# Four stages in one kernel: where weights are prepared, factors computed and inputs loaded

## The edit

- Setup issues only the loads that attention0 needs and two of the eight loads of x; it also computes the statistics and factors of the first four tiles and scales `wq` and `wkv`. The other six loads of x and the weights of moe and attention1 are issued in attention0, behind the key copies of the second sample.
- The factors take nine steps in place of thirteen, by another polynomial. At a stage's end they are computed for all tiles but the last ones, and for the last ones in the stage behind.
- moe's weights are transposed in the last step of attention0 and copied by ScalarE into their own place. attention1's products are made in the last step of moe. The MLP's weights are halved in eleven pieces in moe's loop and transposed in the first steps of attention1.

```diff
 def ln_scales(dve, c, s_ln, at, tiles):
...
-    for turn in range(3):
-        dve.tensor_tensor(tmp, rs, rs, ALU.mult).then_inc(s_ln, 1)
-        dve.wait_ge(s_ln, at + 3 * turn + 5)
-        dve.tensor_tensor(tmp, tmp, half, ALU.mult).then_inc(s_ln, 1)
-        dve.wait_ge(s_ln, at + 3 * turn + 6)
-        dve.scalar_tensor_tensor(rs, tmp, 1.5, rs, ALU.add, ALU.mult).then_inc(s_ln, 1)
-        dve.wait_ge(s_ln, at + 3 * turn + 7)
+    dve.scalar_tensor_tensor(b, a, -10.0 / 3.0, a, ALU.add, ALU.mult).then_inc(s_ln, 1)
+    dve.wait_ge(s_ln, at + 5)
+    dve.scalar_tensor_tensor(r, b, 5.0, r, ALU.add, ALU.mult).then_inc(s_ln, 1)
...
-LN_STEPS = 13
+LN_STEPS = 9
@@ setup, sync
-            for k in range(X_LOADS):
-                sp.dma_start(c.x[:, k * TC:(k + 1) * TC, :], x_dram[:, k * TC:(k + 1) * TC, :]).then_inc(c.s_x[k], 16)
-                if k < len(loads):
-                    loads[k](sp)
+            load_x(sp, c, ins, 0)
+            attention0_load(sp, weights, ins)
+            load_x(sp, c, ins, 1)
@@ setup, scalar
+            act.wait_ge(weights.s_loaded, 16 * ATTENTION0_LOADS)
+            for key in ("wq", "wkv"):
+                act.activation(weights[key][:, :], weights[key][:, :], ACT.Copy, scale=weights["nw"][:, 0:1]).then_inc(s_prep, 1)
@@ setup, vector: statistics and ln_scales of the first 2 * TT tiles, taken out of attention0
+            ln_scales(dve, c, s_in, 3, first)
@@ attention0, sync
                 sp.dma_start(k2[k][DH:P, :, :], k1[k][0:DH, :, :]).then_inc(s_k2, 16)
+                if n == 1:
+                    later(sp)
@@ attention0, tensor
                 if 0 <= n - 1 < B:
                     pe_weighted_values(pe, n - 1, 6)
+                if n == B:
+                    for m in range(3):
+                        pe_turn_following(pe, m)
...
                     pe_out_project(pe, n - 1)
+                if n == B:
+                    for m in range(3, 6):
+                        pe_turn_following(pe, m)
...
                     pe_out_back(pe, n - 1)
+                if n == B:
+                    pe_turn_following(pe, 6)
@@ attention0, vector
                     dve_outputs(dve, n - 1, 7)
+                if n == B:
+                    dve.wait_ge(s_st, ADD_STEPS * (B - 1))
+                    ln_scales(dve, c, s_ls, 0, slice(0, TILES - TT))
...
-            dve.wait_ge(s_st, 4 * B)
-            ln_scales(dve, c, s_in, 3 + LN_STEPS, slice(0, TILES))
+            dve.wait_ge(s_st, ADD_STEPS * B)
+def moe_turn(pe, c, w, m, bank):
+    blocks = moe_blocks(w, m)
+    if blocks is None:
+        return pe.transpose(bank[:, 0:E], w["gn"][:, :], c.id32[0:E, 0:E])
+    for at in range(0, blocks.shape[1], P):
+        last = pe.transpose(bank[:, at:at + P], blocks[:, at:at + P], c.id32[:, :])
+    return last
@@ moe, tensor, behind the last pe_down
+                if n == RUNS:
+                    pe.wait_ge(following.s_loaded, 16 * ATTENTION1_LOADS)
+                    pe.wait_ge(s_r, IT * RUNS)
+                    attention1_turn(pe, c, following, pU[0]).then_inc(s_pT, 1)
@@ moe, tensor, behind pe_back
+                if n == RUNS:
+                    pe.wait_ge(s_pd, 1)
+                    attention1_multiply(pe, following, products, pU[1]).then_inc(s_pm, 1)
@@ moe, vector, behind dve_weigh 9
+                if n == RUNS:
+                    dve.wait_ge(s_st, ADD_STEPS * (RUNS - 1))
+                    ln_scales(dve, c, s_ln, LN_STEPS, slice(0, TILES - T4))
@@ moe, vector, at the end of the step
+                if n == 1:
+                    ln_scales(dve, c, s_ln, 0, slice(TILES - TT, TILES))
@@ moe, scalar, behind act_gate
+                if n == RUNS:
+                    act.wait_ge(s_pT, 1)
+                    attention1_take_turned(act, products, pU[0]).then_inc(s_pd, 1)
+                    act.wait_ge(s_pm, 1)
+                    act.wait_ge(s_pz, 2)
+                    attention1_take(act, products, pU[1])
...
+                if 3 <= n < 3 + MLP_HALVES:
+                    halve(act, n - 3)
@@ moe, gpsimd: in front of the four small tiles that vector waits for
+            gp.memset(products['wq'][:, :, :], 0.0).then_inc(s_pz, 1)
+            gp.memset(products['wk'][:, :, :], 0.0).then_inc(s_pz, 1)
...
+            attention1_spread(gp, following, products)
+def attention1_take(act, products, bank):
+    HD = H1 * DC
+    wq, wk, wv = (products[key] for key in ("wq", "wk", "wv"))
+    act.activation(wq[:, :, 0:DC], bank[:, 0:HD].rearrange("p (h d) -> p h d", d=DC), ACT.Copy)
+    act.activation(wk[:, :, 0:DC], bank[:, HD:2 * HD].rearrange("p (h d) -> p h d", d=DC), ACT.Copy)
+    act.activation(wv[:, :], bank[:, 2 * HD:3 * HD], ACT.Copy)
+    for b in range(4):
+        act.activation(wq[:, :, DC + b:DC + 4 * DR:4],
+                       bank[:, 3 * HD:3 * HD + H1 * DR].rearrange("p (h d) -> p h d", d=DR), ACT.Copy)
@@ attention1, tensor, in front of the loop
+            for m in range(2):
+                pe_turn_following(pe, m)
@@ attention1, tensor, behind pe_front; parts 4 and 5 follow in step -1
+                if n == -2:
+                    for m in range(2, 4):
+                        pe_turn_following(pe, m)
@@ attention1, vector, behind dve_front; parts 4 and 5 follow in step -1
+                if n < 0:
+                    for m in range(2):
+                        dve_take_following(dve, 2 * (n + 2) + m)
@@ attention1, vector, behind dve_take_heads 2
+                if n == 2:
+                    ln_scales(dve, c, s_ln, 0, slice(TILES - 2 * TT, TILES))
+                if n == B + 1:
+                    dve.wait_ge(s_st, ADD_STEPS * (B - 1))
+                    ln_scales(dve, c, s_ln, LN_STEPS, slice(0, TILES - TT))
                 if 0 <= n - 2 < B:
                     dve_measure(dve, n - 2, 2)
                     dve_measure(dve, n - 2, 3)
@@ attention1, scalar
-            ahead(act)
@@ mlp, vector
+            dve_front(dve, 0)
...
+                if n == 2:
+                    ln_scales(dve, c, s_ln, 0, slice(TILES - TT, TILES))
@@ build
+        def later(sp):
+            for k in range(2, X_LOADS):
+                load_x(sp, c, ins, k)
+            moe_load(sp, w1, ins)
+            attention1_load(sp, w2, ins)
```

More of the change, by code:

```diff
@@ L51, in __getitem__, with tensors @@
         return self.tensors[key]
+def tensors(nc, ctx, name, dt=F32, **shapes):
+    return {key: ctx.enter_context(nc.sbuf_tensor(f"{name}_{key}", list(shape), dt)) for key, shape in shapes.items()}
 X_LOADS = 8
@@ L129, in measure, with load_x, setup @@
     last.then_inc(s_st, 1)
-def setup(nc, c, ins, loads):
+def load_x(sp, c, ins, k):
+    tiles = slice(k * TILES // X_LOADS, (k + 1) * TILES // X_LOADS)
+    sp.dma_start(c.x[:, tiles, :], ins["L0_attn_tokens"].rearrange("b (t p) d -> p (b t) d", p=P)[:, tiles, :]).then_inc(c.s_x[k], 16)
+def setup(nc, c, ins, weights):
     with ExitStack() as ctx:
@@ L204, in _ @@
             dve.tensor_copy(cT[:, :, :].rearrange("p l b -> p (l b)"), psc[:, 0:2 * B]).then_inc(s_cTs, 1)
+            first = slice(0, 2 * TT)
+            dve.wait_ge(c.s_x[0], 16)
+            for t in range(2 * TT):
+                last = dve.bn_stats(c.stat[:, t, :], c.x[:, t, :])
+            last.then_inc(s_in, 1)
+            dve.wait_ge(s_in, 1)
+            for t in range(2 * TT):
+                last = dve.bn_aggr(c.agg[:, t, :], c.stat[:, t, :])
+            last.then_inc(s_in, 1)
+            dve.wait_ge(s_in, 2)
+            dve.tensor_copy(c.mv[:, first, :], c.agg[:, :, :]).then_inc(s_in, 1)
+            dve.wait_ge(s_in, 3)
+            ln_scales(dve, c, s_in, 3, first)
             dve.wait_ge(s_mod, 1)
@@ L252, in sem @@
             return ctx.enter_context(nc.semaphore('a_' + name))
-        wq, wkv, wo, nw, gam, gk = (weights[key] for key in ('wq', 'wkv', 'wo', 'nw', 'gam', 'gk'))
+        wq, wkv, wo, gam, gk = (weights[key] for key in ('wq', 'wkv', 'wo', 'gam', 'gk'))
         QK = QW + KW
@@ L661, in _ @@
         def _(dve):
[L662 to L674, removed]
             for n in range(-3, B + 1):
@@ L812, in _ @@
         def _(act):
-            act.wait_ge(weights.s_loaded, 16 * ATTENTION0_LOADS)
-            for w in (wq, wkv):
-                act.activation(w[:, :], w[:, :], ACT.Copy, scale=nw[:, 0:1]).then_inc(s_prep, 1)
             for n in range(-3, B + 1):
+                if n == B:
+                    for m in range(3):
+                        act_take_following(act, m)
                 if 0 <= n + 2 < B:
@@ L851, in _ @@
                     act_gate(act, n - 1)
+                if n == B:
+                    for m in range(3, MOE_TURNS):
+                        act_take_following(act, m)
                 if 0 <= n < B:
@@ L930, in moe_load, with moe_blocks, moe_turned, moe @@
     sp.dma_start(w["bias"][:, :], ins["L0_ffn_bias_e"].partition_broadcast(P)).then_inc(w.s_loaded, 16)
-def moe(nc, c, weights, ahead):
+MOE_TURNS = 7
+def moe_blocks(w, m):
+    IT = (E * EI + SI) // P
```

(127 more changed lines are left out.)

113 lines of the change are left out of this document (58 added, 55 removed).

## What the kernel has to compute

```python
x = tokens                                             # (32, 256, 128)
sa, ca, ga, sb, cb, gb = modulation(c0)                # silu(c) @ wmod, gates kept off zero
x = x + ga * attention0(layernorm(x) * (1 + ca) + sa)
x = x + gb * experts(layernorm(x) * (1 + cb) + sb)
sa, ca, ga, sb, cb, gb = modulation(c1)
x = x + ga * attention1(layernorm(x) * (1 + ca) + sa)
x = x + gb * mlp(layernorm(x) * (1 + cb) + sb)
```

## Where the time went without the edit

| | |
|---|---|
| time, median of 3 | 2126.95 us (2126.47 to 2128.8) |
| the profiled execution | 2126.03 us, span 2124.1 us |
| TensorE (PE) busy | 2019.2 us, 95% of the span |
| VectorE (DVE) busy | 1648.8 us, 78% |
| ScalarE (ACT) busy | 1433.4 us, 67% |
| GpSimd (POOL) busy | 615.6 us, 29% |
| granted TensorE clock, mean | 0.978 |
| start of the last copy of statistics in attention0, moe, attention1 | 998.81, 1331.89, 1770.44 us |
| start of the first normalisation in moe, attention1, mlp | 1007.85, 1340.62, 1780.17 us |

### One profiled run, no edit

The page is one execution under the profiler, slowest core; times in us unless marked ns, Lnnn a source line. Parts: engine busy times, 40 slices in busy tenths (PEclk is TensorE's granted clock), DMA queues, the critical chain, the costliest instruction groups (busy, mean ns, idle before and its releaser), DMA issues. The chain is left out here.

```text
span 2124.1 us, 40168 instructions
## 1 busy us (share of the span) xinstructions
PE 2019.2 (95%) x14693; PEld 1356.0 (64%) x14693; DVE 1648.8 (78%) x3999; ACT 1433.4 (67%) x1915; POOL 615.6 (29%) x859
## 2 busy tenths in 40 slices
PE   2899999999999999997899999799999996999998
PEld 1577777777777777776444444577777773444443
DVE  3888988888988888873666775577777766999997
ACT  1688777888777888774577776566666663555554
POOL 1344444544444544443000000233333330000000
PEclk9899999999999999997899999899999997999999
DMA  6000000000000000001564553000000000000000
GB/s 167 21 21 20 12 21 21 21 21 21 11 21 21 21 21 21 12 21 31 135 131 106 107 121 81 1 2 2 2 2 2 2 2 1 11 16 11 16 11 20
DMA packets 55361, 69.37 MB, mean 33 GB/s; under 512 B 13008, under 2 KB 32640, under 8 KB 55168
## 3 DMA queue, kind: packets, MB, share of 16 engines
q1 hardware_dynamic: 55168, 66.82, 13.4%
HBM read 45.30 MB, written 4.72 MB: 24 GB/s over the span
## 5 line engine op out<-in xcount | busy, mean ns | idle before, releaser
L864 POOL TENSOR_SCALAR_AFFINE_SELECT pr<-pr 128x512 f32<-128x512 f32 x256 | 202.4, 814 | 371.1 <-ACT pr L795 371.1
L422 PE MATMUL a_pO<-va,pr 128*128 128x66 f32 x2048 | 303.1, 271 | 1.9 <-POOL pr L864 1.5
L422 PEld LDWEIGHTS a_pO<-va,pr 128*128 128x128 f32 x2048 | 272.0, 192 | 18.9 <-issue 15.4
L1614 ACT ACTIVATE c_pr<-c_pS 128x1536 f32<-128x1536 f32 x128 | 186.0, 1453 | 119.2 <-PE c_pS L1426 119.2
L1669 POOL TENSOR_SCALAR_AFFINE_SELECT c_pr<-c_pr 128x512 f32<-128x512 f32 x256 | 158.4, 643 | 264.8 <-DVE c_pr L1534 264.8
L761 ACT ACTIVATE sq<-a_pW 128x512 f32<-128x512 f32 x192 | 114.4, 597 | 148.5 <-PE a_pW L363 145.8
L789 ACT ACTIVATE th<-a_pS 128x1536 f32<-128x1536 f32 x128 | 186.0, 1453 | 30.1 <-PE a_pS L407 29.6
L423 PE MATMUL a_pO<-va,pr 128*128 128x66 f32 x1024 | 198.2, 275 | 0.0
L795 ACT ACTIVATE pr<-th 128x1536 f32<-128x1536 f32 x128 | 190.5, 1489 | 3.1
L407 PE MATMUL a_pS<-qs,k 128*128 128x512 f16 (+1 forms) x1024 | 187.3, 326 | 0.9 <-issue 0.9
L1534 DVE TENSOR_SCALAR c_pr<-c_pr 128x1536 f32<-128x1536 f32 x128 | 122.6, 958 | 78.4 <-ACT c_pr L1614 78.4
(11 more groups left out here) (245 smaller groups left out, 4425.1 us busy)
## 6 DMA issues: line engine op xcount, KB each, us to landing
b_cwB<-b_by_expert SPq DMA_DIRECT2D x64, 512.0 KB, 8.5
k<-k SPq DMA_DIRECT2D x64, 256.0 KB, 3.6
x<-in_L_attn_tokens_dram SPq DMA_DIRECT2D x8, 512.0 KB, 7.1
out_dram<-x SPq DMA_DIRECT2D x16, 256.0 KB, 2.3
d_h<-in_L_ffn_h_w_dram SPq DMA_DIRECT2D x2, 1024.0 KB, 7.7
b_by_expert<-b_cwT SPq DMA_DIRECT2D x64, 8.0 KB, 1.8
wmod<-in_L_wmod_dram SPq DMA_DIRECT2D x2, 384.0 KB, 4.1
d_w<-in_L_ffn_w_w_dram SPq DMA_DIRECT2D x3, 256.0 KB, 3.2
```

What stands on the lines that cost most here:

```text
L422: pe.matmul(out, w[:, hh * N + t * P:hh * N + (t + 1) * P], v[:, 0, p, :], start=True, stop=t == 0)
L864: last = gp.affine_select(out=part, in_=part, compare_op=ALU.is_ge, fill=0.0, base=0, pattern=[[0, HPG], [1, P]], channel_multiplier=-1)
L1614: act.activation(pr[g][:, :, :], pS[:, :, 0:N + P], ACT.Exp, scale=float(1.0 / np.sqrt(np.float32(DQ)))).then_inc(s_ex, 1)
```

## On the chip

Faster: a run takes 1.8% less time than it did.

The changed kernel took 2088.86 us, the median of four executions (2086.25 to 2091.16), beside 2126.89 us before (2126.47 to 2128.8). The ratio is 0.982, with a 95% interval of 0.9806 to 0.9834. The profiled execution has a span of 2087.0 us against 2124.1 us, so 37.1 us went.

A forecast was written before the change was run, and what follows sets the result against it. TensorE was taken as busy nearly throughout the stages, standing still only at the start and three stage ends. Savings of 21 + 3.7 + 2.6 + 6.9 - 2.5 = 31.7 us gave 2095.5 us, range 2087 to 2104 us.

The forecast's parts named there:

- Start: Kernel start to first normalisation: it should start at about 17.7 us instead of 38.55 us, 21 us saved.
- End of attention0: Gap after the first attention: 8.9 us falls to about 2.2, transposes in the last step cost 3 us; 3.7 saved.
- End of moe: Experts' stage, 8.6 us gap: ScalarE's copies outlast statistics by 2 us, MLP's transposes and copies expose about 3.5; 2.6 saved.
- End of attention1: Gap of 9.6 us after the second attention: nine factor steps stay exposed with 2.1, barrier with 0.5; 6.9 us saved.
- Costs inside the loops: Weight halving in the experts' loop and short factor steps added inside the loops: 2.5 us set against the savings.
- The way to the other side: Bulk loads in second sample delay key copies, halving disturbs experts' loop: together 40 us, giving 2135 us; slower 0.02.

## Review

### Why the prediction was right on the sum, and which step of it failed

The kernel became 38.0 us faster (2126.89 to 2088.86 us, ratio 0.982); 31.7 us were predicted. The main cause is the one that was named: time in which TensorE waited at the stage boundaries, for the issuing of loads, for factors and for weights, is gone. The traces show 45.3 us less there, 21.5 of them at the start, of which the stages gave 8.2 us back, so that the span became 37.1 us shorter. TensorE's idle time fell by 29.8 us, and its busy time by 7.3 us with the same instructions, at a mean granted clock of 0.986 in place of 0.978. Each of the terms below is read from these two traces; runs with one part put back tested the start, the factors and the transposes at the end of attention0, and for attention1's products and the MLP's weights there is no such run.

- **Start, 21 us predicted.** The first normalisation starts at 17.1 us instead of 38.6 us, 21.5 us earlier, and the first sample ends 20.9 us earlier. Setup had ended only when its last load was issued. With all loads issued in setup again, the first normalisation came 14.2 us later and the kernel took 2105.7 us. With the factors and the weight scaling put back into attention0, the first sample ended 4.1 us later. The last 3 us are mainly a shorter way from the start of the stage to TensorE's first instruction (1.4 us) and an earlier end of setup (0.8 and 0.4 us). The shorter polynomial is only some 0.7 us of them: on four tiles the thirteen steps took 2.4 us and the nine 1.7 us at the same place in setup. The reason was right, and so was the size.
- **End of attention0, 3.7 us predicted.** The gap shrank by 6.75 us, as forecast, and the last step, into which the transposes were put, took 14.8 us in place of 13.5 us: 5.5 us. Another 0.8 us was lost in the stage's first samples. The transposes were counted with 3 us, partly paid back by a higher clock. In a second execution of the same program the step took 11.6 us, at the full clock, and 18.7 us, nearly all at the lower one, in a kernel that differs only in later stages. At a like clock they cost some 3 us, an estimate from four traces with them (1.00, 0.77, 0.68 and 0.54 of full speed: 11.6, 14.8, 16.2 and 18.7 us) and two without (0.63 and 0.64: 13.5 and 14.1 us). So the 3 us fit, and what came back by the clock, 1.7 us in the first trace, differs from execution to execution. With the transposes back in moe, the next stage's first samples came 3.9 us later.
- **End of moe, 2.6 us predicted: this step failed.** It was that ScalarE's copies of the products outlast the statistics by 2 us, and that the MLP's transposes expose 3.5 us at the head of attention1. The copies ended at 1306.0 us and the statistics at 1306.1 us, so nothing was exposed: TensorE, busy with the experts' last products just before and at the full clock, made attention1's products in 1.1 us, against 2.0 us at a clock of 0.50 before, and ScalarE's copies began 0.16 us apart though each lasts 0.28 us. The transposes fell into TensorE's and VectorE's waits and exposed 1.0 us, at a mean clock of 0.82 against 0.70 before. The gap itself shrank by 8.0 us, so this place gave 7.0 us. The 4.4 us that this term lacked are most of the difference between 31.7 us and the 37.1 us of the traces.
- **End of attention1, 6.9 us predicted.** The gap shrank by 9.0 us, and the nine factor steps stood exposed with 2.2 us: 6.8 us. The first samples of mlp, which began at a lower clock than before, took 0.8 us of it. With the factor steps moved in front of the last addition, where VectorE waits for TensorE, the last addition to the first of mlp took 2.7 us less.
- **Costs inside the loops, 2.5 us predicted** for the halving and the short factor steps together. The size is nearly right, the parts were not forecast: the halving cost nothing, and the factor steps 3.1 us (1.0 in moe, 0.35 in attention1, 1.7 in mlp, where VectorE has no pause).
- **The way to the other side**, bulk loads that hold up the key copies and a halving that disturbs every step, did not come: from the second sample of attention0 on, the lead stayed between 20.6 and 20.9 us up to the last step but one.

Moving the factors was worth less than it seems: with all of them computed by thirteen steps at the three ends again, the kernel took 2096.6 us, 7.8 us more, and the traces put 5.6 us of that on the factors, of the 9.3 us that they take at the ends. In this the four steps that the new polynomial saves are contained.

### What to carry to other kernels

Where stages are closed by barriers, look at each boundary for what ends last on any engine: an issue queue with work for later stages counts as much as a calculation. What is moved out of a boundary should go where its engine waits in the stage in front; a few short dependent steps put into a loop whose engine has no pause cost their full length (1.7 us in mlp). A gain of two or three us at the end of a stage can't be read from the whole time where TensorE's clock changes there, but it can be read from the trace, stretch by stretch.

### What the runs showed of the hardware

TensorE's granted clock at the end of attention0 differed between executions of the same program: the last step took 14.76 us in one and 11.64 us in another, and in programs with the same work in that step between 11.6 and 18.7 us. In two long ones, of 14.76 and 18.70 us, the clock fell from 2.4 to 1.2 GHz in or just behind a stretch in which TensorE had 2.5 us of work in 4 us; one of 11.64 us had two such stretches and kept the full clock. What decides between them is not seen in these rows. The Trainium skill, on the page "TensorE: Matmul & The Clock Gate", in "Part 1: The HAM clock gate (the "warmup" mystery)", says that the watch on TensorE's activity is free-running and does not start with the kernel, so that the number of slow matmuls at the start of one kernel differs from run to run. The two traces of one program, 3.1 us apart in a step in the middle of the kernel, are in keeping with that, but do not test it.

Some short operations of VectorE took longer while GpSimd computed on the gains beside them. The first normalisation of attention0, two instructions, took 1.40 us in the changed kernel and 2.39 us with the preparation put back, each time beside such an operation, and 0.60 us in the kernel before, where GpSimd was done. Two factor steps took 1.20 and 1.19 us in the kernel before beside an operation of 2.48 us, and 0.16 us otherwise. Other steps of VectorE kept their length beside GpSimd, and no run parted the two, so the cause is not shown.
